# Three score banks, three max banks and one written-out order table in an eight-core gated cross-attention and expert kernel

## The diff under test

- PSUM: `work_ps` of six banks takes the place of `scores_ps` (2) and `prep_ps` (4). The first three are score banks, and the score unit u waits for the exponential of u-3; the last three are max banks.
- Max jobs: from the 7th job of batch 0 on all are single matmuls with their own reduction (9 singles in batch 0, 21 in each of the other batches, 78 jobs in all instead of 44; the number of matmuls stays 84). A job waits for whoever read its bank last (`max_free`).
- Order: one table `WORK` gives for each of the 96 steps the jobs as letters, in order, the weigh groups (`w`), the context roundings (`c`) and the gate steps (`g`) among them. Weigh groups no longer stand at every sixth step.
- The high key part of batch 1 is rounded by ScalarE (`KEYS_BY_ACT = 2`) and no longer by GpSimd; `key(1, 2)` moves from step 1 to step 6 and into `misc_ps`.
- SyncE: the four loads of W1 stand ahead of `copy_keys(3)`. GpSimd: `spread_heads(2)` and `(3)` move ahead of the key splitting of their batch.
- Expert up-projections of tile 0: seven inside batch 3, one behind the accumulator's transposes, none between the last weigh group and these transposes.
- Behind the loop `second` and `hidden(1, e)` get other banks and fitting waits: the fifth `second` waits for two sums instead of one, the sixth for four instead of two.

```diff
+    SB, MB = 3, 3
+    EARLY = 7
-    PAIRS_OF_MAX = [(m, m + 2, g, g + 1) for g in range(NG) for m in range(0, MH, 2)]
...
+    SECOND_MAX = [(m, m + 1, g) for g in range(NG) for m in range(MH, MT)]
+    MAX_JOBS = [[(m, m + 2, g) for g in range(NG) for m in range(0, MH, 2)] + SECOND_MAX]
+    MAX_JOBS += [[(m, m + 1, g) for g in range(NG) for m in range(MH)] + SECOND_MAX] * (B - 1)
...
-    OWN_STEPS = (0, 1, 3, 4, 5)
-    NEXT_STEPS = (9, 11, 13, 15, 17, 19, 21, 23)
...
-    HIDDEN_STEPS = (7, 10, 13, 16, 21)
...
+    WORK = [
+        ("m", "mv", "mm", "mvm", "", "m", "mk", "mmm", "wr", "cm", "", "mmv", "m", "cm", "mckm", "m", "wmm",
+         "k", "m", "mm", "wr", "mm", "m", "k"),
+        ("", "mm", "mwm", "", "mvmm", "", "", "mv", "mc", "c", "mmwrm", "mm", "", "kmc", "", "m", "wm", "m",
+         "km", "mm", "", "rmw", "", "k"),
+        ("m", "mm", "vmw", "mv", "m", "mm", "r", "wa", "m", "", "d", "mm", "pm", "wm", "", "v", "mm", "", "v",
+         "", "wy", "rm", "", "m"),
+        ("tm", "ml", "", "w", "mm", "", "m", "mw", "g", "gg", "hr", "h", "g", "w", "g", "h", "", "h", "", "h",
+         "", "s", "whb", "h")]
...
-        scores_ps = psum("scores_ps", [P, 2, 512])
-        prep_ps = psum("prep_ps", [P, 4, 512])
+        work_ps = psum("work_ps", [P, SB + MB, 512])
+        scores_ps, max_ps = work_ps[:, 0:SB], work_ps[:, SB:SB + MB]
...
+        for job, k in max_at.items():
+            if max_size(*job) == 2:
+                max_slot[job] = SB - 1 + 2 * (k % 2)
+            else:
+                max_slot[job] = SB + singles % MB
+                singles += 1
+            used = range(max_slot[job], max_slot[job] + max_size(*job))
+            max_free[job] = max(reader.get(slot, 0) for slot in used)
...
-            copy_keys(3)
             for n in range(4):
                 load_weights(W1, w1, n, w1_loaded)
+            copy_keys(3)
...
             for g in range(NG):
-                split_high(1, g)
                 split_low(1, g)
...
-                if b == 0:
-                    nc.scalar.activation(key_h[0][:, GT * g:GT * g + GT],
+                if b < KEYS_BY_ACT:
+                    nc.scalar.activation(key_h[b][:, GT * g:GT * g + GT],
...
-                if u >= 2:
-                    pe.wait_ge(exp_done, u - 1)
+                if u >= SB:
+                    pe.wait_ge(exp_done, u - SB + 1)
...
-                if NP * b + i >= 2:
-                    pe.wait_ge(max_reduced, NP * b + i - 1)
+                if max_free[b, i]:
+                    pe.wait_ge(max_reduced, max_free[b, i])
...
-                    pe.wait_ge(summed, k - 3 if k < 6 else k - 1)
+                elif k >= 4:
+                    pe.wait_ge(summed, 2 if k == 4 else k - 1)
...
-            hidden(0, NE - 3)
+            for e in late[:-2]:
+                hidden(0, e)
             for v in range(len(units) - GROUP, len(units)):
                 value_unit(v)
-            hidden(0, NE - 2)
+            for e in late[-2:-1]:
+                hidden(0, e)
             transpose_acc(1)
             hidden(0, NE - 1)
```

More of the change, by code:

```diff
@@ L301, in units_of @@
             return STEPS * (b + 1)
[L303 to L327, removed]
+        kinds = {
+            "m": [("max", b, i) for b in range(B) for i in range(len(MAX_JOBS[b]))][FIRST_PAIRS:],
+            "r": [("row", b, n) for b in range(B) for n in range(2)][1:],
+            "k": [("key", b, g) for b in range(B) for g in range(NG)][NG + 2:],
+            "v": [("value", b, g) for b in range(B) for g in range(NG)][NG:],
+            "w": [("weigh", k) for k in range(len(units) // GROUP - 1)],
+            "h": [("hidden", e) for e in range(EARLY)],
+            "c": [("round", b, g) for b in range(2, B) for g in range(NG)],
+            "g": [("gate", i) for i in range(3, GATE_STEPS, 3)],
+            "a": [("acc",)], "d": [("heads",)], "p": [("project",)], "y": [("apply",)], "t": [("tokens",)],
+            "l": [("logits",)], "s": [("gates",)], "b": [("biases",)]}
@@ L329, in jobs_after @@
+        taken = {letter: iter(jobs) for letter, jobs in kinds.items()}
+        steps = {(b, step): [next(taken[letter]) for letter in WORK[b][step]]
+                 for b in range(B) for step in range(STEPS)}
         def jobs_after(u):
@@ L336, in gated_xattn_moe @@
         max_order = [job[1:] for job in order if job[0] == "max"]
[L337 to L341, removed]
+        assert all(order.count(job) == 1 for jobs in kinds.values() for job in jobs)
+        late = list(range(EARLY, NE))
         def rows_of(b):
@@ L362, in gated_xattn_moe @@
         for job in order:
-            if job[0] not in ("max", "query", "select"):
+            if job[0] not in ("max", "query", "select", "weigh", "hidden", "round", "apply", "gate"):
                 bank = FRONT_BANKS.get(job, "misc")
@@ L591, in _ @@
             ctx_low(2, 1)
+            for n in range(2):
+                spread_heads(2, n)
             split_high(2, 0)
@@ L597, in _ @@
                 split_low(2, g)
-            for n in range(2):
-                spread_heads(2, n)
             spread_quads(2)
@@ L602, in _ @@
             ctx_low(3, 1)
+            for n in range(2):
+                spread_heads(3, n)
             split_high(3, 0)
@@ L685, in do @@
                     row_job(*job[1:])
+                elif job[0] == "round":
+                    round_ctx(*job[1:])
+                elif job[0] == "weigh" and GROUP * (job[1] + 1) % STEPS == 0:
+                    finish_acc(GROUP * (job[1] + 1) // STEPS - 1)
             act.wait_ge(key_w_loaded, 16)
@@ L803, in place_row @@
                                       misc_ps[0:KS - SR, 0:(end - first) * P]).then_inc(rows_placed, 1)
-            def do(job):
-                if job[0] == "max":
-                    max_job(*job[1:])
-                elif job[0] == "row" and job[1] == 0:
-                    place_row(job[2])
             def finish_acc():
@@ L1263, in do @@
                     row_job(*job[1:])
+                elif job[0] == "weigh":
+                    for v in range(GROUP * job[1], GROUP * (job[1] + 1)):
+                        value_unit(v)
+                elif job[0] == "hidden":
+                    hidden(0, job[1])
                 elif job[0] == "query":
```

177 lines of the change are left out of this document (84 added, 93 removed).

## What the kernel has to compute

```python
x = x + tanh(g_xattn) * attention(layernorm(x), ctx, ctx)     # 16 heads of 8, 1500 keys
    # softmax(q k^T * SCALE) v, then @ Wo + bo
x = x + tanh(g_ffn) * moe(layernorm(x))
    # gates = softmax(x @ Wg + bg), best 2 of 8 kept and normalised
    # h = gelu(x @ W1[e] + b1[e]); out = sum_e gate_e * (h @ W2[e] + b2[e])
# x (32, 56, 128), ctx (32, 1500, 96), 8 experts with 512 hidden units, all float32
```

## The kernel as it stood

| | us |
|---|---|
| median of 3 runs (lowest, highest) | 140.53 (140.10, 140.84) |
| the profiled execution's own time | 140.59 |
| its span on the slowest core (of 137.3 to 138.7) | 138.7 |
| granted TensorE clock, all cores | 1.000 |
| busy: TensorE 94%, weight load 81%, VectorE 60%, ScalarE 62%, GpSimd 41% | |

### Profiler output for the unedited kernel

How to read it: one execution, slowest core, us unless ns; L and a number is a source line. 1 busy time by engine, 2 the same in 40 slices (tenths; PEclk the granted TensorE clock), 3 DMA queues, 4 the chain that set the end, 5 groups by cost and what they waited for, 6 DMA issues and landing times.

```text
span 138.7 us, 3776 instructions; the slowest of 8 cores (137.3 to 138.7 us)
## 1 busy us (share of the span) xinstructions
PE 130.3 (94%) x1508; PEld 111.7 (81%) x1508; DVE 82.6 (60%) x152; ACT 85.5 (62%) x175; POOL 56.9 (41%) x73
## 2 busy tenths in 40 slices
PE   6899999989999989999997999999989999999992
PEld 6667769868877968888776888787878999999992
DVE  6749857654764626466582875856822456567442
ACT  3366667796856769768665566865845792336400
POOL 7469699799997034999600100004000001400000
PEclk9999999999999999999999999999999999999999
DMA  4982495899999997004998999910000000000000
GB/s 124 177 227 59 100 211 121 185 223 217 215 189 185 197 253 199 0 5 83 198 237 181 227 292 295 344 39 0 0 5 0 5 0 5 0 0 17 0 5 19
DMA packets 5632, 16.77 MB, mean 121 GB/s; under 512 B 1327, under 2 KB 2956, under 8 KB 5614
## 3 DMA queue, kind: packets, MB, share of 16 engines
q1 hardware_dynamic: 5214, 15.68, 47.9%
q10 hardware_dynamic: 400, 0.85, 2.5%
HBM read 7.15 MB, written 0.11 MB: 52 GB/s over the span
## 4 chain that ended last, share of the span: by engine, by line
PE 68%; SPq 11%; ACT 6%; DMA 5%; issue 4%; DVE 3%; POOL 1%; ACTq 0%; POOLq 0%
PE scores_ps L1120 15%; PE pv_ps L1135 14%; SPq L428 11%; PE prep_ps L1223 10%; PE prep_ps L1207 8%; PE prep_ps L1063 8%; PE misc_ps L1085 4%; ACT prob_all L721 3%; DMA keys<-key_h 3%; PE scores_ps L1207 3%; DMA x_nat<-x_dram 2%; DVE part_max L782 2%; ACT q_quad L651 1%; PE misc_ps L1040 1%; POOL key_l L543 1%
## 5 line engine op out<-in xcount | busy, mean ns | idle before, releaser
L782 DVE TENSOR_REDUCE part_max<-prep_ps 128x2 f32<-128x1000 f32 (+1 forms) x44 | 50.1, 1151 | 26.4 <-PE prep_ps L1063 26.1
L721 ACT ACTIVATE prob_all<-scores_ps 125x448 f32<-125x448 f32 x96 | 49.2, 543 | 19.4 <-PE scores_ps L1120 16.9
L1120 PE MATMUL scores_ps<-q_quad,keys 97*125 97x224 f32 x192 | 39.3, 295 | 2.3 <-ACT prob_all L721 0.8
L1120 PEld LDWEIGHTS scores_ps<-q_quad,keys 97*125 97x125 f32 x192 | 30.2, 187 | 12.3 <-issue 5.6
L1063 PE MATMUL prep_ps<-key_h,q_h 128*128 128x500 f32 x84 | 27.3, 402 | 0.0
L1135 PE MATMUL pv_ps<-prob_all,val_gelu 125*17 125x112 f32 x768 | 21.8, 260 | 0.6 <-issue 0.6
L1135 PEld LDWEIGHTS pv_ps<-prob_all,val_gelu 125*17 125x17 f32 x768 | 17.5, 97 | 2.6 <-ACT prob_all L721 0.8
L543 POOL TENSOR_TENSOR key_l<-key_full,key_h 128x500 fp32r<-128x500 f32 x12 | 15.1, 1258 | 1.1 <-ACT key_full L638 0.4
L483 POOL TENSOR_TENSOR rstd<-var_eps,minus_half 112x1 f32<-112x1 f32 x4 | 2.2, 550 | 30.7 <-DVE var_eps L767 30.7
L1063 PEld LDWEIGHTS prep_ps<-key_h,q_h 128*128 128x128 f32 x84 | 13.0, 191 | 1.7 <-issue 1.1
L1207 PE MATMUL prep_ps<-x2T,w 128*128 128x112 f32 x96 | 12.6, 275 | 0.0
(11 more groups left out here) (124 smaller groups left out, 155.0 us busy)
## 6 DMA issues: line engine op xcount, KB each, us to landing
keys<-key_h SPq DMA_DIRECT2D x28, 187.5 KB, 4.1
w<-W_dram SPq DMA_DIRECT2D x8, 512.0 KB, 11.0
keys<-key_l SPq DMA_DIRECT2D x14, 187.5 KB, 4.0
ctx_gelu<-ctxT_dram SPq DMA_DIRECT2D x2, 562.5 KB, 8.5
keys<-key_h SPq DMA_DIRECT2D x12, 62.5 KB, 2.3
ctx_gelu<-ctxT_dram SPq DMA_DIRECT2D x3, 187.5 KB, 4.7
ctx_gelu<-ctxT_dram ACTq DMA_DIRECT2D x1, 562.5 KB, 5.5
keys<-key_l SPq DMA_DIRECT2D x6, 62.5 KB, 2.7
```

Of the source, the lines that this page charges most:

```text
L721: nc.scalar.activation(prob_of(u), scores_ps[0:KP, u % 2, 0:HALF], ACT.Exp, scale=SCALE).then_inc(exp_done, 1)
L782: nc.vector.reduce_max(part, max_banks(b, i)[:, :, 0:CK], AX_X).then_inc(max_reduced, 1)
L1120: last = mm(scores_ps[0:KP, u % 2, (g % 2) * QN:(g % 2 + 1) * QN], keys[0:KS, b % 2, g, t], q_quad[b % 2][0:KS, g], start=True, stop=True)
```

## On the chip

The edit saved 4.2% of the run time.

The changed kernel takes 134.37 us (median of 4 runs, 134.13 to 135.22); the kernel before, beside it, 140.69. The ratio is 0.9575, with an interval from 0.9513 to 0.9636: faster. The forecast was 134.7 with a range from 132.9 to 138.0. Medians are of all executions, ratios and intervals of the fast ones alone, without those in which the cores of one die were slower at a lower granted clock.

The account below looks back on a forecast made before the run. TensorE was taken to bound the kernel from unit 12 on, with 8.4 us of stalls. 31.36 + (71.8 + 0.46 + 0.90) + 1.65 + 26.7 = 132.9 us span; plus 1.89 less 0.06 gives 134.7, range 132.9 to 138.0.

Parts of the forecast that it names:

- Unit 12 itself should not move: Second half of batch 0's heads: still starts at 31.36 us, since the DMAs ahead keep their order and splits.
- The longer idle time ahead of unit 12: Sign of being right: TensorE idles longer before 31.36 us, as work moved behind it, 0.46 us more there.
- The sum of the work: TensorE from unit 12 to the last weigh group: 71.8 us before, plus 0.46 moved over the border and 0.90 up-projection.
- the 1.0 "for what a walk by minimal distances doesn't see": Part of the 1.65 us of stalls left: hand-overs, and ScalarE waiting in order for row or key jobs.
- the 0.65 that the walk had counted: Stalls left in the new table: 0.25 at batch 3's row job, 0.15 at `heads`, 0.25 at context 3.
- The open wait for the accumulator's copy: Tail: transposes wait openly for VectorE's copy, 0.60 us of stall, as 0.98 us of up-projection leaves.
- The wait on more sums: Tail: the fifth and sixth `second` wait for more sums, 0.1 or 0.2 us, included in the 1.0.
- the price of a split pair: VectorE: two single reductions cost 143 ns more than a pair, 34 of them 4.9 us over the span.
- The stalls move: Half of the old stalls return elsewhere on TensorE and ScalarE, 4.2 us in place of 1.65: 137.3 us; chance 0.20.
- W1 ahead of the last keys: Batch 3's key copies queue behind W1's loads and unit 72 waits 4 us, despite 7 us slack: 138.7; chance 0.05.
- Nothing to gain: TensorE's distances are its true pace and the table only shuffles them: 140.3 us; chance 0.05.
- Three banks of single maxima: TensorE waits at singles for reductions; 0.09 us each uses up the gain, 0.12 gives 142.3 us; chance 0.08.

Follow-up runs that it names:

- experiment 5: The changed kernel with batch 3's key copies again ahead of the four W1 loads on SyncE's queue: 134.94 us, ratio 0.959 to the kernel before.
- 6: The changed kernel with six up-projections inside batch 3, the seventh between the last weigh group and the accumulator's transposes: 133.93 us, ratio 0.950.
- experiment 7: The changed kernel with six up-projections inside batch 3 and two expert-sum banks exchanged, so the sixth `second` waits for three sums: 133.16 us, ratio 0.9487.
- Experiment 8: Changed kernel, six up-projections inside batch 3, batch 1's heads spread ahead of key splits: 134.62 us; ScalarE also issuing three key copies, 134.94, or 133.71 with exchanged sum banks.
- experiment 3: The changed kernel with the old job order and old GpSimd queue order: 139.2 us with three score banks, 140.87 with two.
- experiment 4: The changed kernel with its single maxima in two of the three max banks: 140.93 us, ratio 1.0005 to the kernel before.
- experiment 1: The changed kernel, table untouched, with scores in only two of their three banks: 142.85 us, ratio 1.0124 to the kernel before.
- the 2 by 2 table: Old order with two and three score banks, 140.87 and 139.2 us; new order with two and three, 142.85 and 134.37 us.
- experiment 2: The changed kernel with jobs at their old steps but the new queue order: 145.44 us with three score banks, 145.27 with two.

## Looking back

### Why the prediction was right, and which of its steps were not

**Unit 12.** Put at 31.36, it starts at 31.69 on the slowest core, and at 31.47 against 31.18 in the median of the cores. A start later than 31.4 was one of the prediction's own signs of being wrong. The step that failed is "Unit 12 itself should not move": I followed the moved key group along SyncE's queue and not along GpSimd's to q_h. A max matmul waits 0.5 to 0.6 us for q_h on all eight cores (0.56 on this one); on four of them a key copy comes later still, so that the wait costs less than it lasts. The longer idle time ahead of unit 12 did not come either: TensorE is idle for 0.56 of the 12.13 us ahead of it, where before it was 0.59 of 12.56. What it costs is 0.3 us at most: the three runs with the same front part (experiments 5, 6 and 7) start unit 12 at 31.21, 31.30 and 31.19 in the median of the cores. Experiment 8 takes the wait away and wins 0.3 us on the median core, none on the slowest.

**Work and stalls up to the last weigh group.** From 31.69 to 105.41 are 73.72 us. The sum of the work was 71.8 + 0.46 + 0.90 = 73.16, which leaves 0.56 us of stalls where I had 1.65. This is what is left of a sum of estimated costs, 1.3 us of them put for small jobs, so it is good to a few tenths. The mis-sized term is the 1.0 "for what a walk by minimal distances doesn't see": in this stretch there is next to nothing of it, and 0.56 stands close to the 0.65 that the walk had counted. Batch 1 in about 21 us: 20.80. The last weigh group ending at about 106.2: 105.41. No pair in batch 3 waiting 0.4: none does.

**The tail.** TensorE's timeline of after behind the loop, the answer to the earlier trace rows:
```profile
104.14 1.34 PE L1145 MATMUL pv_ps<-prob_all,val_gelu 125*17 125x112 f32 x48
106.00 0.65 PE L1157 MATMUL misc_ps<-key_w,acc 128*112 128x128 f32 x4 [0.51 <-DVE acc L815]
106.48 1.04 PE L1217 MATMUL work_ps<-x2T,w 128*128 128x112 f32 x8
...
112.49 1.12 PE L1217 MATMUL work_ps<-x2T,w 128*128 128x112 f32 x8
113.70 1.10 PE L1233 MATMUL work_ps<-w,ctx_gelu 128*112 128x128 f32 x8
```
The open wait for the accumulator's copy was put at 0.60: the weigh group and the wait take 1.86 us, 0.59 more than the group's 1.27. The wait on more sums was put at 0.1 or 0.2 and shows at 1.21 against 0.96 in experiment 7, and as 0.3 in the stretch behind unit 95, so it costs 0.25 to 0.3 and was a little too cheap. The tail was 27.0 us, forecast 26.7.

**VectorE.** Forecast 87 to 88 us busy, measured 85.0, up by 2.4 where I had 4.9. The step that failed is the price of a split pair, 143 ns, which is a difference of mean durations. Reductions that follow one another overlap; six in a row in VectorE's timeline of after:
```profile
22.06 3.71 DVE L788 TENSOR_REDUCE part_max<-work_ps 128x1 f32<-128x500 f32 x6 [0.51 <-PE work_ps L1073]
```
That is 0.62 each and not 0.67. The estimate by the Trainium skill's "VectorE: DVE Perf Modes", section on the TRN2 errata, 4.3 us by its fixed cost per PSUM operation, is nearly twice the measured 2.4 as well: an operation begins before the one ahead of it has ended, by 0.05 us in this row of six (673 ns each, 0.62 apart). Neither touched the time, as VectorE has a third of its time to spare.

**The rivals.** *The stalls move*: they did not; 0.56 us of the 8.4 are left, and an old order keeps some of them even with the third bank (experiment 3). *W1 ahead of the last keys*: no difference (experiment 5); the slack that was worked out is there. *Nothing to gain*: TensorE's distances in after are the minimal ones, batch after batch. *Three banks of single maxima*: no such wait with three; with two banks they use up the whole gain (experiment 4). What no rival named is that the table alone would be slower than the kernel before (experiment 1): the forecast gave bank and table each their own stalls to remove and added them, while the 2 by 2 table shows that the new order gains only with the third bank, and that the bank is worth three times as much under it. The time of the change, which has both, could not show this; the expectations of experiment 1 (136.5 to 137.5 for 142.85) did.

**The sum.** Measured span less forecast: 0.33 for unit 12, less 1.09 for stalls, 0.3 for the tail, which is about 0.5 below 132.9 as it should be (132.4). The misses are of opposite sign and partly cancel, so 134.24 against 134.7 looks better than the terms are; that much of the nearness is luck.

### What to carry to other kernels

Read an in-order engine's timeline from start to start and give every job its smallest distance; the rest is stall, and each stall has a named place, which an engine that reads 94% busy does not show. Banks and order are one decision: here one bank more was worth 2.8 us under the old order and 8.2 under one that runs that far ahead, and this order without the bank was slower than the old one. When a job is moved, follow each of its instructions along each queue, and when a step is taken out for use elsewhere, look at whose wait it had covered.

### What the runs showed of the hardware that was not expected

In experiment 2 every core idled its TensorE for about 2.1 us on the same wait (2.12 to 2.15 on all eight). In the stretch from 39.40 to 41.90 us, which begins some 1.0 to 1.3 us behind the end of the wait, the granted clock was 0.50 to 0.57 on five of them and 1.00 on the other three, though all had been back at work. Stretches of one of the five (core 3): the stall, what followed, in two rows, and later.
```profile
35.50:38.10 2.60, 0.51 (x2) 0.08 (x1) 0.85 (x2) 0.60 (x2) 2.52 (x4) 1.00 0.98 212
39.40:41.90 2.50, 2.50 (x51) 2.06 (x49) 0.97 (x2) 0.72 (x2) 2.42 (x3) 0.52 0.90 250
41.90:44.00 2.10, 2.10 (x11) 1.73 (x11) 0.92 (x2) 1.01 (x3) 0.78 (x1) 0.75 0.27 66
44.00:50.00 6.00, 5.74 (x78) 4.78 (x79) 4.22 (x8) 4.25 (x10) 2.12 (x4) 1.00 0.96 204
```
So TensorE ran at 1.2 GHz instead of 2.4 through nearly all of the second stretch and half of the third: the weigh group there lasted 2.44 us and not 1.34. A core that kept its clock spans 139.4 us and one that lost it once 140.7 to 140.9, so the fall costs about 1.4 us on top of the stall. The kernel of experiment 2 with two banks shows the same: cores that kept the clock span 141.7 to 142.0 us, those that lost it 143.1 to 143.3. In each execution of the kernel with three the slowest core was one that fell. That makes an idle stretch of TensorE dearer than its length, and not on every run alike. What decides between cores with the same wait stays open.

The second surprise is the DMA engines: two small key copies that took 4.9 and 3.1 us took 6.03 and 6.91 where ScalarE's queue carried key copies beside them, in the two rows of experiment 8. The Trainium skill, "DMA: Bandwidth & Descriptors", section "Queues, rings and completion order", says that each DMA engine takes turns between the queues it has work for, a packet at a time; by that rule a second queue shares the engines rather than adding to them, and these two runs agree (the copies of SyncE's queue slow down, and unit 12 comes no earlier).
